# Second attention: head products of slots 5 to 8 added up by TensorE instead of VectorE

### What does this kernel compute?

```python
def modulated_linear(x, s, aff_w, aff_b, w, b):
    style = s @ aff_w.T + aff_b
    w_mod = w[None, :, :] * style[:, None, :]
    demod = jax.lax.rsqrt(jnp.sum(w_mod * w_mod, axis=2) + EPS)
    w_mod = w_mod * demod[:, :, None]
    return jnp.einsum('bni,boi->bno', x, w_mod) + b
B, N, F = x.shape            # 8, 128, 128
H = 16
D = F // H                   # 8
kx = modulated_linear(x, s, k_aff_w, k_aff_b, k_w, k_b).reshape(B, N, H, D)
q = k = v = kx
scores = jnp.einsum('bnhd,bnjd->bnhj', q, k) / math.sqrt(D)
A = jax.nn.softmax(scores, axis=-1)
out = jnp.einsum('bnhj,bnjd->bnhd', A, v).reshape(B, N, F)
out = modulated_linear(out, s, o_aff_w, o_aff_b, o_w, o_b)
```

### Which lines change?

For pairs 1, 2 and 3 VectorE adds up only slots 0 to 4. For slots 5 to 8, TensorE adds the eight elements of a head by eight accumulating products with the identity as weights (`late_scores`, 128 strided columns each, into bank 3), at the head of each round, ahead of `inverse_spread`. ScalarE copies the 128 sums of each partition into `gram` (`late_copy`), between `inverse_wide` and `inverse_read`. Pair 0 is left as it was.

```diff
--- before.py
+++ after.py
@@ -56,6 +56,7 @@
 LOGIT_BANK = (4, 7)
 KEY_BANK = (1, 3, 2, 2)
 VALUE_SLOTS = (6, 6, 6, 10)
+NEAR_SLOTS = 5
 ROUTE_AFTER = (5, 8)
 WMOD_AFTER = (20, 24)
 MAX_AFTER = 1
@@ -203,6 +204,7 @@
             sem("cb_mm"), sem("cb_read"), sem("weighted_done"), sem("acc_done"), sem("x1_done"))
         rows_read, rows_out, cb_land = sem("rows_read"), sem("rows_out"), [sem(f"cb_land{e}") for e in range(E)]
         kx_dup = sem("kx_dup")
+        dots_done, late_mm, late_read = sem("dots_done"), sem("late_mm"), sem("late_read")
         kx_mm, sub_done, soft_exp, prod_near, prod_far = (
             sem("kx_mm"), sem("sub_done"), sem("soft_exp"), sem("prod_near"), sem("prod_far"))
         near_done, doubled, far_done = sem("near_done"), sem("doubled"), sem("far_done")
@@ -613,6 +615,18 @@
                            start=n == 0, stop=n == H1 - 1, is_transpose=True)
                 m.then_inc(att_mm, 1)
 
+            def late_scores(q):
+
+                pe.wait_ge(dots_done, q + 1)
+                if q >= 2:
+                    pe.wait_ge(late_read, q - 1)
+                late = H1 - NEAR_SLOTS - (H1 - NEAR)
+                for d in range(D1):
+                    m = mm(bank[3][:, 0:2 * late * H1], C("ident"),
+                           view(dots, 128 * NEAR_SLOTS + d, [[128 * NEAR, 2], [128, late], [D1, H1]]),
+                           start=d == 0, stop=d == D1 - 1)
+                m.then_inc(late_mm, 1)
+
             def inverse_spread(q):
 
                 pe.wait_ge(inv_spread, q + 1)
@@ -632,6 +646,7 @@
             last = BATCH // 2 - 1
             ahead = FIRST_CHUNK[JOBS_PER_LAYER]
             for q in range(last):
+                late_scores(q + 1)
                 inverse_spread(q)
                 if q >= 1:
                     output(2 * q - 1)
@@ -741,6 +756,8 @@
             def far_scores(q):
 
                 act.wait_ge(near_done, q + 1)
+                if q >= 1:
+                    act.wait_ge(late_read, q)
                 activate(gram[:, :, H1:2 * H1, 1:H1 // 2], gram[:, :, 0:H1, 1:H1 // 2], ACT.Copy).then_inc(doubled, 1)
                 act.wait_ge(doubled, q + 1)
                 activate(gram[:, :, 0:H1, NEAR:H1],
@@ -755,6 +772,14 @@
                 act.wait_ge(soft_exp, q + 1)
                 pair = amat[:, q % 2, :, :, :].rearrange("p t h s -> p (t h s)")
                 activate(pair, pair, ACT.Exp, scale=float(D1) ** -0.5).then_inc(soft_all, 1)
+
+            def late_copy(q):
+
+                act.wait_ge(late_mm, q)
+                act.wait_ge(sub_done, q)
+                late = H1 - NEAR_SLOTS - (H1 - NEAR)
+                activate(view(gram[:], NEAR_SLOTS, [[2 * H1 * H1, 2], [1, late], [H1, H1]]),
+                         view(bank[3], 0, [[late * H1, 2], [H1, late], [1, H1]]), ACT.Copy).then_inc(late_read, 1)
 
             def inverse_wide(q):
 
@@ -838,6 +863,7 @@
             ahead = FIRST_CHUNK[JOBS_PER_LAYER]
             for q in range(last):
                 inverse_wide(q)
+                late_copy(q + 1)
                 inverse_read(q)
                 if q >= 1:
                     block_output(2 * q - 1)
@@ -1150,14 +1176,18 @@
 
                 pair = kx2[:, 2 * q:2 * q + 2, :]
                 dve.wait_ge(kx_dup, min(q, 2) + 1)
-                return mark(v.tensor_tensor(dots.rearrange("p (t s c) -> p t s c", t=2, s=NEAR),
+                if q >= 2:
+                    dve.wait_ge(late_mm, q - 1)
+                v.tensor_tensor(dots.rearrange("p (t s c) -> p t s c", t=2, s=NEAR),
                                             view(bank[KEY_BANK[q]], 256 * (q // 2 * (q % 2)), [[128, 2], [0, NEAR], [1, 128]]),
-                                            view(pair, 0, [[256, 2], [D1, NEAR], [1, 128]]), ALU.mult))
-
-            def near_scores(q, done):
-
-                dve.wait_ge(dve_chain, done)
-                v.tensor_reduce(view(gram[:], 0, [[2 * H1 * H1, 2], [1, NEAR], [H1, H1]]), dots.rearrange("p (t s h d) -> p t s h d", t=2, s=NEAR, h=H1),
+                                            view(pair, 0, [[256, 2], [D1, NEAR], [1, 128]]), ALU.mult).then_inc(dots_done, 1)
+
+            def near_scores(q):
+
+                dve.wait_ge(dots_done, q + 1)
+                n = NEAR_SLOTS if q else NEAR
+                v.tensor_reduce(view(gram[:], 0, [[2 * H1 * H1, 2], [1, n], [H1, H1]]),
+                                dots.rearrange("p (t s h d) -> p t s h d", t=2, s=NEAR, h=H1)[:, :, 0:n, :, :],
                                 AX.X, ALU.add).then_inc(near_done, 1)
 
             def maxima(q):
@@ -1200,18 +1230,18 @@
                 v.tensor_tensor(att_t[:, b % 2, :], bank[4 + b % 2][:, 0:128], inv_t[:, b // 2 % 2, b % 2, :],
                                 ALU.mult).then_inc(att_read, 1)
 
-            s = head_products(0)
-            near_scores(0, s)
+            head_products(0)
+            near_scores(0)
             s = maxima(0)
             less_maximum(0, s)
             last = BATCH // 2 - 1
             for q in range(last):
-                s = head_products(q + 1)
+                head_products(q + 1)
                 if q >= 1:
                     normalised(2 * q - 1)
                 inverse(q)
                 near_values(2 * q)
-                near_scores(q + 1, s)
+                near_scores(q + 1)
                 near_values(2 * q + 1)
                 normalised(2 * q)
                 s = maxima(q + 1)
```

### What did one profiled run look like?

How to read it: one execution, slowest core, us unless ns; L and a number is a source line. 1 busy time by engine, 2 the same in 40 slices (tenths; PEclk the granted TensorE clock), 3 DMA queues, 4 the chain that set the end, 5 groups by cost and what they waited for, 6 DMA issues and landing times.

```text
span 285.8 us, 4406 instructions
## 1 busy us (share of the span) xinstructions
PE 243.8 (85%) x1546; PEld 180.8 (63%) x1546; DVE 207.9 (73%) x364; ACT 174.8 (61%) x348; POOL 102.0 (36%) x76
## 2 busy tenths in 40 slices
PE   7675999899987989999842665989799999999993
PEld 2363545455564768888631664877588888888882
DVE  5099888777866787766889999859765565566564
ACT  1033556556457669999526334567668778877881
POOL 5087000000000058483386347400174474563110
PEclk9756899999999899999995796899999999999999
DMA  7823100000000049120022000000195202000001
GB/s 183 269 73 110 40 0 2 3 0 2 2 2 0 0 154 374 69 73 0 0 75 75 0 0 1 2 0 2 27 358 208 73 9 68 0 0 2 1 0 73
DMA packets 5059, 16.67 MB, mean 58 GB/s; under 512 B 589, under 2 KB 589, under 8 KB 4973
## 3 DMA queue, kind: packets, MB, share of 16 engines
q1 hardware_dynamic: 5038, 16.40, 17.7%
HBM read 15.81 MB, written 0.59 MB: 57 GB/s over the span
## 4 chain that ended last, share of the span: by engine, by line
PE 63%; DVE 21%; ACT 6%; issue 5%; DMA 3%; DVEq 0%
PE bank L305 62%; DMA early<-in_cond_pack 3%; DVE early L1153 3%; ACT probs L662 3%; DVE g_lo L1114 2%; DVE val L1160 2%; DVE bank L1166 1%; DVE negm L967 1%; DVE probs L1190 1%; DVE total L1181 1%; DVE cbs L1123 1%; ACT g_hi L662 1%; DVE vst L895 1%; PE bank L334 1%; ACT early L662 1%
## 5 line engine op out<-in xcount | busy, mean ns | idle before, releaser
L1114 DVE TENSOR_TENSOR g_lo<-bank,g_hi 128x512 fp32r<-128x512 f32 x96 | 66.1, 690 | 40.0 <-ACT bank L662 38.4
L1264 POOL TENSOR_TENSOR x<-x,weighted 128x512 f32<-128x512 f32 x26 | 33.5, 1290 | 65.3 <-DVE weighted L1101 33.8
L662 ACT ACTIVATE g_hi<-bank 128x512 fp32r<-128x512 f32 x64 | 38.3, 598 | 18.8 <-PE bank L305 18.7
L305 PE MATMUL bank<-g_hi,w_hi 128*128 128x512 f32 x96 | 38.6, 403 | 3.7 <-DVE g_lo L1114 3.0
L305 PE MATMUL bank<-mo_hi,w_hi 128*128 128x512 f32 x96 | 38.6, 402 | 0.4 <-DVE mo_lo L942 0.4
L662 ACT ACTIVATE bank<-bank 128x512 f32<-128x512 f32 x64 | 38.0, 594 | 0.0
L305 PE MATMUL bank<-g_hi,w_lo 128*128 128x512 f32 x96 | 37.9, 395 | 0.0
L305 PE MATMUL bank<-g_lo,w_hi 128*128 128x512 f32 x96 | 37.8, 394 | 0.0
L305 PE MATMUL bank<-mo_hi,w_lo 128*128 128x512 f32 x96 | 37.7, 393 | 0.0
L305 PE MATMUL bank<-mo_lo,w_hi 128*128 128x512 f32 x96 | 37.6, 392 | 0.0
L1254 POOL TENSOR_TENSOR w_lo<-raw,w_hi 128x512 fp32r<-128x512 f32 (+1 forms) x16 | 29.7, 1855 | 1.3
(11 more groups left out here) (160 smaller groups left out, 411.8 us busy)
## 6 DMA issues: line engine op xcount, KB each, us to landing
raw<-in_w_layer SPq DMA_DIRECT2D x8, 512.0 KB, 3.7
probs<-comb_rows SPq DMA_DIRECT2D x7, 512.0 KB, 5.2
val<-comb_rows SPq DMA_DIRECT2D x6, 512.0 KB, 7.8
raw<-in_w_layer SPq DMA_DIRECT2D x8, 256.0 KB, 2.7
early<-in_cond_pack SPq DMA_DIRECT2D x1, 1145.6 KB
xT<-in_x_t SPq DMA_DIRECT2D x1, 512.0 KB, 10.1
out_t<-x SPq DMA_DIRECT2D x2, 256.0 KB, 2.0
const<-in_const_pack SPq DMA_DIRECT2D x1, 469.0 KB, 10.8
```

Of the source, the lines that this page charges most:

```text
L305: return nc.tensor.matmul(dst, lhs, rhs, start=start, stop=stop, **kw)
L662: return nc.scalar.activation(dst, src, func, **kw)
L1114: v.tensor_tensor(g_lo[:, c % 3, :], bank[1 + c % 3][:], g_hi[:, c % 3, :].bitcast(F32), ALU.subtract).then_inc(lo_done, 1)
L1264: p.tensor_tensor(x1[:, tokens], before[:, tokens], weighted[:, j % 2, :], ALU.add).then_inc(acc_done, 1)
```

### What were the times without the change?

| | us |
|---|---|
| time, median of 2 runs | 291.81 (291.63 to 291.99) |
| time of the profiled execution | 287.58 |
| its span in the profile | 285.8 |

### Faster or slower?

The kernel now needs 1.3% more time.

The change made the kernel slower: the ratio of its time to the time of the kernel before is 1.0133, with a 95% interval of 1.0112 to 1.0153 (43 and 42 runs). On the 291.81 us of before that is about 3.9 us. The plain medians, 292.22 and 291.4 us, stand closer together, because executions of both kernels differ by several us in the clock that they are granted; the ratio leaves the disturbed ones out.

What follows compares the result with a forecast made beforehand. VectorE was taken to set the pace in the second attention, TensorE in the experts behind. Rounds 1, 0 and 2 summed as 0.7 - 0.7 + 1.2 = 1.2 us gained, giving 290.6 us, between 289.0 and 294.0.

Steps and rivals of the forecast that it cites:

- What VectorE sheds: Second attention, near-score sum: five slots of nine take 1.4 us instead of 2.54, 1.1 us less in each of three rounds.
- the price of the late sum: TensorE, second attention: eight late products take 2.1 us at full clock, from four float32 products of 128 columns taking 1.05.
- Forecast for this round: Round 1: slot sums end near 168.5 instead of 168.1, VectorE waits from 168.2, about 0.7 of 1.1 us stay.
- a way to the other side: Round 2's clock falls or strided columns stream slower: late sum 4 us; with round 0, 2 to 3 us longer, near 294.3.
- the added work would keep the clock up in round 2: Round 2, TensorE: added work shortens its idle time, so the clock more likely than not stays up.
- round 2, forecast to gain 1.2 us: Round 2 of the second attention: if the clock stays up, 1.2 us are gained.
- Round 0 was forecast to lose 0.7 us: Round 0: the late sum starts from a cold clock and takes up to 4 us; 0.7 us lost.
- ScalarE's added copy: ScalarE, second attention: the copy, some 0.4 us, falls into time in which ScalarE waits.
- the forecast 1.2: Sum over rounds 0 to 2 of the second attention: 1.2 us gained, passed on by the experts behind, bound by TensorE.

### Why was the prediction wrong?

Rounds 0, 1 and 2 are the three turns of the loop of the second attention, each counted from the start of one reduction to the maxima to the start of the next. The late sum is the eight products by which TensorE adds up slots 5 to 8 in each. The stage is the attention from the start of its first head product to the start of its last subtraction of a maximum.

The main cause of the slower time is the pace at which TensorE takes columns that lie 32 bytes apart. The late sum took 3.98 us in rounds 1 and 2, where the granted clock fell to 0.50 midway, and 3.98 us again where products of zeros kept it at 1.00; the same number of products on contiguous columns took 2.05 us at full clock. Since they stand ahead of the products that VectorE waits for, this change of the access pattern alone turned the stage from 34.9 us (contiguous) into 39.8 us (strided), against 36.5 us before. The late sums of rounds 1 and 2 account for 3.9 of these 4.9 us directly. The whole kernel went from a ratio of 0.9885 (0.9786 to 0.9983) to one of 1.0133 (1.0112 to 1.0153). The contiguous version adds up the wrong elements, so it measures the price and is no kernel to use.

- What VectorE sheds was right. Forecast were 1.1 us a round; its sum fell from 2.54 to 1.47 us.
- The step that failed is the price of the late sum, put at 2.1 us at full clock from four key products that took 1.05 us. Those read contiguous columns. The right size of the term was 4.0 us, almost twice as much. With it TensorE needed 6.78 us from the end of the head products to the end of the slot sums in round 1, and VectorE, early by 1.07 us, waited 2.62 us there. Forecast for this round was a gain of 0.7 us; it lost 1.48 us. The prediction named slow strided columns only as a way to the other side, priced at 2 to 3 us together with a fallen clock, gave them no chance of their own, and left the 294.3 us of that way out of its range. The stage lost 3.3 us.
- The Trainium skill, page "Advanced Engine Details and Errata", section "SBUF Cachelines", says that lines are 16 bytes and that a line needs at least two hits to hide the latency of the memory. The runs agree: elements 32 bytes apart, one hit a line, took 3.98 us at full clock, elements 16 bytes apart, also one hit a line, went at the same pace while the clock was full (four records in 0.95 us, against eight with contiguous columns), and elements 8 bytes apart, two hits a line, took 2.23 us.
- That the added work would keep the clock up in round 2 came true for the slot sums, which took 1.91 us instead of 3.62. But the clock fell in the middle of the late sums of rounds 1 and 2, and their length ate the gain: round 2, forecast to gain 1.2 us, lost 0.26. With contiguous columns both rounds ran at 1.00 and took 8.41 and 8.42 us, against 9.46 and 10.34 before, gains of 1.05 and 1.92 us.
- Filling TensorE's idle time with products of zeros, so that the clock stayed at 1.00 in rounds 1 and 2, left the strided late sum at 3.98 us and brought back only 0.9 us of the stage. Both rounds then took 10.34 us, 1.9 us more than with contiguous columns at the same clock. So the low clock is the smaller part of the loss.
- Round 0 was forecast to lose 0.7 us. It lost 1.57 us in the changed kernel and still 1.37 us with contiguous columns. TensorE begins there at a clock of 0.50 after an idle 8.26 us, and the late sum took 4.09 and 3.78 us. No run had the clock up in that round. So even with the price as assumed the rounds would have come out as -1.37, +1.05 and +1.92 us, a gain of 1.6 us near the forecast 1.2 only because misses cancel.
- ScalarE's added copy, taken as free, was free. With it in place but the late products left out, the stage took 35.78 us, 0.7 us less than before. That also bounds the idea: 3.2 us less on VectorE bought only 0.7 us in the stage when TensorE did nothing, as in round 1 the clock fell to 0.55 and slot sums took 3.54 us instead of 1.91. That the longer idle time let it fall was not shown: TensorE idled 3.51 us there before the change as well.

The sum of rounds closes: +1.57, +1.48 and +0.26 us in rounds 0, 1 and 2 make the 3.3 us of the stage. Within 0.1 us its parts are 6.6 us more waiting of VectorE before it scales the slot sums, less 3.2 us that its sum got shorter.

### What carries over to other kernels?

Take the price of a product from a row with the same access pattern, not only the same shape: here columns 32 bytes apart doubled it, columns 8 bytes apart hardly changed it, and the step of the innermost dimension stood in the diff. Idle time of the new engine doesn't make the work that is moved to it free. Ask which product the pacing engine waits for next, and whether the moved work stands ahead of it in that engine's order. The granted clock differed between these kernels in the same round, so compare such variants round by round, with the granted clock beside each.

### What was not expected of the hardware?

The late sum on strided columns does not care for TensorE's clock: 4.09 us at 0.50 and 3.98 us at 1.00, about 0.25 us a record of 128 columns. On contiguous columns it took 3.78 and 2.05 us. So at the low clock the stride costs only 0.3 us, and the whole price shows when the clock is up; a trace taken at the low clock would have hidden it. Nor does the price grow evenly with the distance: at full clock 8 bytes cost 0.2 us more than contiguous columns, while 16 bytes go at the pace of 32.
